# No picked table: 101 gathers, row copies shared by SyncE and ScalarE, GpSimd held near TensorE, sums turned once

### What does this kernel compute?

```python
emb = jax.vmap(lambda tab, idx: tab[idx])(tables, cat_features)      # 26 x 512 x 128
emb_btd = jnp.transpose(emb, (1, 0, 2))
wide_num = jax.nn.relu(numerical @ w_wide + b_wide)                  # 512 x 13 @ 13 x 1
linear_output = jnp.sum(emb_btd, axis=1) + wide_num
x = jnp.concatenate([numerical, emb_btd.reshape(512, 26 * 128)], axis=1)
x = jax.nn.relu(x @ W1 + b1)                                         # 3341 x 256
x = jax.nn.relu(x @ W2 + b2)                                         # 256 x 128
return jax.nn.sigmoid(x @ W3 + b3 + linear_output)                   # 512 x 128
```

### What does the change do?

Table 12 is gathered like the others, so GpSimd has 101 gathers, and the pieces, the comparisons and the picking matmuls are gone. SyncE fetches samples 0 to 63 of tile (0, 2) and all of (0, 3); ScalarE fetches samples 64 to 127 of (0, 2) and all of (0, 1), no longer four rows after each half. Before a half, GpSimd waits until TensorE has turned the half six (LEAD) and more before it. W1 comes in six pieces: two at the start, the others each ahead of 32 of SyncE's rows. At the end of the body the four chunks of the running sum are turned back at once, and the late tiles are then added to the turned sums in PSUM as they were gathered. The row numbers of tile (1, 0) take one step fewer.

```diff
-BY_SYNC = [(0, 2), (0, 3)]
-BY_SCALAR = [(0, 1)]
+
+BY_SYNC = [(0, 2, 0, 64), (0, 3, 0, 128)]
+BY_SCALAR = [(0, 2, 64, 128), (0, 1, 0, 128)]
+LEAD = 6
 REGS = 32
-ROWS_A_STEP = 4
-PICK_TABLE = 12
-PICK_RING = 6
-PICK_PIECE = 4
-W1_CUTS = [0, 2, 8, 17, 26]
+ROWS_A_PIECE = 12
+PIECES_AHEAD = 4
+W1_CUTS = [0, 2, 6, 11, 16, 21, 26]
+W1_AHEAD = 2
...
-    OTHERS = [t for t in range(1, T) if t not in LATE_TABLES and t != PICK_TABLE]
+    OTHERS = [t for t in range(1, T) if t not in LATE_TABLES]
     PARTS = [(t, q) for t in OTHERS[:-4] for q in range(2)] + [(0, 0)]
-    PARTS += [(t, q) for t in OTHERS[-4:-1] for q in range(2)] + [(0, 1)]
-    PARTS += [(t, q) for t in OTHERS[-1:] for q in range(2)]
+    PARTS += [(t, q) for t in OTHERS[-4:] for q in range(2)] + [(0, 1)]
     LAST = len(PARTS)
-    assert HALF == 2 and LAST == (BODY - 1) * 2 and PARTS[0][1] == 0 and PARTS[1][1] == 1
-
-
-    PICK_PARTS = (2, LAST - 8)
-    PICK_END = LAST - 7
+    assert HALF == 2 and LAST == BODY * 2 and PARTS[0][1] == 0 and PARTS[1][1] == 1
...
-            return total[c % 2][:, 0:D]
+            return total[c % 2][:, c // 2 * D:(c // 2 + 1) * D]
...
-            for i, loaded in enumerate(w1_loaded):
+
+            def load_w1(i):
                 lo, hi = W1_CUTS[i], W1_CUTS[i + 1]
                 sp.dma_start(w1[:, lo:hi, :], W1[NUM + lo * D:NUM + hi * D, :].rearrange("(t d) n -> d t n", d=D)
-                             ).then_inc(loaded, 16)
-
-
+                             ).then_inc(w1_loaded[i], 16)
+
+            for i in range(W1_AHEAD):
+                load_w1(i)
+
+
+
+            cuts = iter(range(W1_AHEAD, len(w1_loaded)))
             sp.wait_ge(bytes_ready, 1)
-            for t, c in BY_SYNC:
-                for lo in range(0, P, REGS):
+            for t, c, first, behind in BY_SYNC:
+                for lo in range(first, behind, REGS):
+                    for i in itertools.islice(cuts, 1):
+                        load_w1(i)
                     regs = load_places(sp, t, c, lo)
                     for i in range(REGS):
-                        fetch_row(sp, regs[i], t, c, lo + i)
+                        fetch_row(sp, regs[i], t, c, lo + i, fetched[t, c, first])
...
+            for i, part in enumerate(PARTS):
+                if i > LEAD and by_pool(i):
+                    gp.wait_ge(turned, i - LEAD)
+                for t, c in tiles(i):
+                    if (t, c) == (1, 0):
+                        gp.wait_ge(next_steps, 3)
+                        gather(1, 0, next_row[:, :], gathered[i])
+                    elif (t, c) != (0, 0) and not rows_apart(t, c):
+                        if (t, c) == (1, 2):
+                            gp.wait_ge(rows_ready, 1)
+                        gather(t, c, column(t, c), gathered[i])
...
-            for i in range(LAST):
-                if i + 1 < LAST:
-                    turn_part(i + 1)
-                for j in blocks(i):
-                    pick_block(j)
-                if i + 1 < LAST:
-                    sum_part(i)
-                if i == PICK_PARTS[0] - 1:
+            for i in range(LAST - 1):
+                turn_part(i + 1)
+                sum_part(i)
+                if i == 1:
...
-            def begin_total(c):
-
-                pe.wait_ge(late_added, (c + 1) * LATE)
-                if c >= 2:
-                    pe.wait_ge(y_ready, c - 1)
-                nc.tensor.matmul(total_of(c), sum_chunk(c), ident[:, :], start=True, stop=False, skip_group_check=True)
+            def begin_totals():
+
+
+                pe.wait_ge(added, LAST)
+                for c in range(CH):
+                    mm = nc.tensor.matmul(total_of(c), sum_chunk(c), ident[:, :], start=(c < 2), stop=False,
+                                          skip_group_check=True)
+                mm.then_inc(totals_begun, 1)
...
+                    begin_totals()
                 else:
+                    if c >= 2:
+                        layer3(c - 2)
                     sum_tile(n - 1)
-                    begin_total(c - 1)
-                if c >= 2:
-                    layer3(c - 2)
+                sum_tile(n)
                 turn_tile(n + 1)
-                sum_tile(n)
-                if 1 <= c < CH - 1:
+                if c >= 1:
                     layer2(c - 1)
             sum_tile(TILES - 1)
-            layer2(CH - 2)
             layer2(CH - 1)
             layer3(CH - 2)
-            begin_total(CH - 1)
             layer3(CH - 1)
...
             def add_tile(n):
+
                 c, g = divmod(n, LATE)
-                dve.wait_ge(late_copied, n + 1)
-                if n == 0:
-                    dve.wait_ge(added, LAST)
-                else:
+                dve.wait_ge(totals_begun, 1)
+                if c >= 2:
+                    dve.wait_ge(y_ready, c - 1)
+                if n > 0:
                     dve.wait_ge(late_added, n)
-                nc.vector.tensor_tensor(sum_chunk(c), late_turn(n), sum_chunk(c), ALU.add).then_inc(late_added, 1)
+                dve.wait_ge(late_gathered[n], 16)
+                nc.vector.tensor_tensor(total_of(c), total_of(c), emb[:, LATE_TABLES[g], c, :], ALU.add
+                                        ).then_inc(late_added, 1)
...
-            places = [(t, c, b) for t, c in BY_SCALAR for b in range(P)]
-            regs = []
-            for i in range(LAST):
-                act.wait_ge(turned, i + 1)
-                if i < PIECES:
-                    load_piece(act, i)
-                for t, c, b in places[i * ROWS_A_STEP:(i + 1) * ROWS_A_STEP]:
-                    if b % REGS == 0:
-                        regs = load_places(act, t, c, b)
-                    fetch_row(act, regs.pop(0), t, c, b)
+            for t, c, first, behind in BY_SCALAR:
+                for lo in range(first, behind, REGS):
+                    regs = load_places(act, t, c, lo)
+                    for i in range(REGS):
+                        fetch_row(act, regs[i], t, c, lo + i, fetched[t, c, first])
+                    del regs
```

More of the change, by code:

```diff
@@ L1 @@
+import itertools
 from contextlib import ExitStack
@@ L35, in build @@
     ROW = D * 4
-    PER = V // P
-    REST = V - PER * P
-    BLOCKS = PER + 1
     HALF = CH // 2
     HW = HALF * P
-    PIECES = PER // PICK_PIECE + 1
-    assert 0 < REST <= P and PER % PICK_PIECE == 0
     assert LATE == 2 and B == CH * P and D == P and H2 == P and KH == 2 and T * CH <= P and W1_CUTS[-1] == T
-    assert all(t == 0 for t, c in BY_SYNC + BY_SCALAR)
-    OTHERS = [t for t in range(1, T) if t not in LATE_TABLES and t != PICK_TABLE]
+    APART = {(t, c) for t, c, lo, hi in BY_SYNC + BY_SCALAR}
+    assert APART == {(0, 1), (0, 2), (0, 3)}
+    OTHERS = [t for t in range(1, T) if t not in LATE_TABLES]
     PARTS = [(t, q) for t in OTHERS[:-4] for q in range(2)] + [(0, 0)]
-    PARTS += [(t, q) for t in OTHERS[-4:-1] for q in range(2)] + [(0, 1)]
-    PARTS += [(t, q) for t in OTHERS[-1:] for q in range(2)]
+    PARTS += [(t, q) for t in OTHERS[-4:] for q in range(2)] + [(0, 1)]
     LAST = len(PARTS)
-    assert HALF == 2 and LAST == (BODY - 1) * 2 and PARTS[0][1] == 0 and PARTS[1][1] == 1
-    PICK_PARTS = (2, LAST - 8)
-    PICK_END = LAST - 7
+    assert HALF == 2 and LAST == BODY * 2 and PARTS[0][1] == 0 and PARTS[1][1] == 1
     def tiles(i):
@@ L62, in tiles @@
         return [(t, q + 2 * j) for j in range(HALF)]
-    def blocks(i):
-        lo, hi = PICK_PARTS
-        return range((i - lo) * BLOCKS // (hi - lo), (i + 1 - lo) * BLOCKS // (hi - lo)) if lo <= i < hi else range(0)
     def rows_apart(t, c):
[L69 to L76, removed]
+        return (t, c) in APART
+    assert PARTS[0] == (1, 0)
     def by_pool(i):
@@ L124, in build @@
         next_neg = sb("next_neg", [P, 1])
-        next_sum = sb("next_sum", [P, 1])
         next_row = sb("next_row", [P, 1], I32)
@@ L160, in build @@
         y = sb("y", [P, CH, D])
[L164 to L171, removed]
         first_layer = [[bank(f"first_layer{k}_{q}") for q in range(2)] for k in range(KH)]
@@ L176, in build @@
         idx_bank, num_bank = total
-        pick_bank, pick_row = total
         wide_cols, vec_place = total[0][:, 0:CH], total[0][:, CH:CH + KH + 2]
@@ L198, in build @@
         bytes_ready = sem("bytes_ready")
[L199 to L209, removed]
+        fetched = {(t, c, lo): sem(f"fetched{t}_{c}_{lo}") for t, c, lo, hi in BY_SYNC + BY_SCALAR}
         num_turned = sem("num_turned")
@@ L223, in build @@
         late_gathered = [sem(f"late_gathered{n}") for n in range(TILES)]
+        totals_begun = sem("totals_begun")
         late_turned = sem("late_turned")
@@ L238, in build @@
         SMALL = 7
[L240 to L245, removed]
-            else:
-                eng.dma_start(block_rows[0:REST, PER, :], tables[PICK_TABLE, PER * P:V, :]).then_inc(blocks_loaded[i], 16)
         def load_places(eng, t, c, lo):
@@ L252, in load_places, with fetch_row @@
             return regs
```

(93 more changed lines are left out.)

### What does the profiler show before the change?

One profiled execution on the slowest core, in us unless ns is written; L12 is line 12 of the kernel. 1 busy time (PEld: TensorE's weight loads), 2 busy tenths in 40 slices (PEclk: granted clock), 3 DMA queues, 4 the chain that ended last, 5 costly groups with the idle time before them and its releaser, 6 DMA issues.

```text
span 235.9 us, 2252 instructions
## 1 busy us (share of the span) xinstructions
PE 126.2 (54%) x476; PEld 82.6 (35%) x476; DVE 76.9 (33%) x182; ACT 6.2 (3%) x18; POOL 93.1 (39%) x106
## 2 busy tenths in 40 slices
PE   2638200059000700060002719999999999999695
PEld 0415100034000300030002206666666666667594
DVE  3150000033000200110003018677667666845352
ACT  0200000000000000000000000000000000000052
POOL 5777777777777777777771000000000000000000
PEclk9999999999855555575555667999999999999999
DMA  5997613565545443362422003400000000000001
GB/s 150 331 262 170 106 47 51 52 47 103 54 61 45 103 57 48 52 97 54 52 54 63 5 2 93 138 9 4 4 5 4 2 2 1 2 6 2 1 13 34
DMA packets 11244, 14.06 MB, mean 60 GB/s; under 512 B 3308, under 2 KB 8015, under 8 KB 11231
## 3 DMA queue, kind: packets, MB, share of 16 engines
q0 software_dynamic: 3104, 6.36, 20.7%
q1 hardware_dynamic: 4768, 3.80, 5.4%
q10 hardware_dynamic: 3359, 3.76, 5.2%
HBM read 13.65 MB, written 0.26 MB: 59 GB/s over the span
## 4 chain that ended last, share of the span: by engine, by line
SPq 57%; issue 34%; PE 5%; DMA 1%; DVE 1%; ACT 0%; DVEq 0%
SPq L256 50%; SPq L251 7%; PE first_layer L358 1%; PE first_layer L421 1%; DMA first_cat<-in_r_cat_features 1%; PE first_layer L436 1%; PE total L444 1%; DMA emb<-in_L_rec_tables 0%; PE total L431 0%; PE turn L412 0%; PE turn L344 0%; ACT y L642 0%; PE total L320 0%; DVE row_idx L503 0%; DVE cat_row L495 0%
## 5 line engine op out<-in xcount | busy, mean ns | idle before, releaser
L299 POOL DMA_INDIRECT emb<-in_L_rec_tables,row_idx x95 | 89.7, 944 | 29.0 <-issue 29.0
L358 PE MATMUL first_layer<-emb_t,w 128*128 128x256 f32 x184 | 54.4, 423 | 68.2 <-issue 61.3
L358 PEld LDWEIGHTS first_layer<-emb_t,w 128*128 128x128 f32 x184 | 37.6, 212 | 94.4 <-issue 81.8
L369 PE MATMUL total<-hot,block_rows 128*128 128x512 f32 (+1 forms) x98 | 53.8, 656 | 24.8 <-issue 24.8
L546 DVE COPY emb_t<-turn 128x256 f32<-128x256 f32 x46 | 19.4, 422 | 105.4 <-remote 78.3
L526 DVE TENSOR_SCALAR hot<-total,row_no 128x512 f32<-128x512 f32 x49 | 35.3, 742 | 0.0
L369 PEld LDWEIGHTS total<-hot,block_rows 128*128 128x128 f32 (+1 forms) x98 | 17.5, 211 | 32.0 <-issue 32.0
L344 PE MATMUL turn<-ident,emb 128*128 128x128 f32 x92 | 20.3, 304 | 9.0 <-DMA emb<-in_L_rec_tables,row_idx 5.5
L344 PEld LDWEIGHTS turn<-ident,emb 128*128 128x128 f32 x92 | 13.9, 156 | 16.3 <-DMA emb<-in_L_rec_tables,row_idx 6.6
L553 DVE TENSOR_TENSOR emb_sum<-turn,emb_sum 128x256 f32<-128x256 f32 x44 | 18.3, 415 | 0.0
L533 DVE TENSOR_SCALAR wide<-total,b_sb 128x4 f32<-128x4 f32 x1 | 0.2, 222 | 31.6 <-issue 31.6
(11 more groups left out here) (54 smaller groups left out, 34.2 us busy)
## 6 DMA issues: line engine op xcount, KB each, us to landing
emb<-in_L_rec_tables SPq DMA_DIRECT2D x256, 0.5 KB
block_rows<-in_L_rec_tables ACTq DMA_DIRECT2D x12, 256.0 KB, 2.9
w<-in_L_rec_W SPq DMA_DIRECT2D x2, 1152.0 KB
emb<-in_L_rec_tables ACTq DMA_DIRECT2D x128, 0.5 KB
emb<-in_L_rec_tables,row_idx POOLq DMA_INDIRECT x95
w<-in_L_rec_W SPq DMA_DIRECT2D x1, 768.0 KB
w<-in_L_rec_W SPq DMA_DIRECT2D x1, 256.0 KB
pick_cat<-in_r_cat_features ACTq DMA_DIRECT2D x1, 256.0 KB
```

Of the source, the lines that this page charges most:

```text
L299: nc.gpsimd.indirect_dma_start(emb[:, t, c, :], None, rows, bass.IndirectOffsetOnAxis(ap=index, axis=0)).then_inc(landed, 16)
L358: mm = nc.tensor.matmul(first_half(k, q), w1[:, t, chunk(k)], emb_t[:, i % SLOTS, :], start=False, stop=False, skip_group_check=True)
L369: mm = nc.tensor.matmul(pick_bank[:, :], block_rows[0:n, j, :], hot[0:n, j % PICK_RING, :], start=(j == 0), stop=(j == PER))
```

### How long did it take before?

| | us |
|---|---|
| median of three runs | 236.61 (236.02 to 236.94) |
| the profiled execution, timed | 237.66 |
| its span in the profile | 235.9 |
| TensorE busy | 126.2 |
| VectorE busy | 76.9 |
| GpSimd busy | 93.1 |

### Faster or slower?

Faster: a run takes 20.1% less time than it did.

The median after is 189.39 us (187.53 to 189.66, five runs) against 236.61 us before (236.02 to 236.94, now five runs): the ratio is 0.7993, with a 95% interval of 0.7952 to 0.8034. The profiled execution took 189.04 us, its span is 187.1 us.

The account below looks back on a forecast made before the run. SyncE's single-row copies were taken to bound the kernel: GpSimd done at 135 us, 128 remaining rows 51 us, to 186 us, last half and tail 16 us, making 202 us. Predicted 203 us, between 176 and 236 us.

Parts of the forecast that it names:

- What bounds the kernel: SyncE's single-row copies: some 2 us each for about 64 rows, then 32 in about 12.8 us; TensorE is no bound.
- six as the forecast has it: On GpSimd, six more gathers of 944 ns with 0.30 us between them, so 101 take 126 us.
- Fewer rows on SyncE: SyncE's queue has 192 rows, not 256: 64 out by 135 us, the other 128 take 51 us, to 186 us.
- The limit on GpSimd: GpSimd's stops: one at a weight piece behind SyncE's rows costs a little, partly given back by faster rows.
- Slow issue tied to running gathers: SyncE's queue steps take 0.7 us while gathers run; assumed, not shown, as SyncE stayed slow some 15 us after.
- The strongest counter-case: TensorE's stalls of 20 us and more stay; GpSimd has some 75 gathers left at 140 us; end 250 us; slower: 0.21.
- The sum: Without stops GpSimd is done at 135 us, SyncE's rows at 186, last half and tail 16 us more: 202 us.
- The tail: After SyncE's last row, the last half and the tail take 16 us, as before the change.

### Why was the prediction right in direction and range, and 14 us too high?

**What bounds the kernel: right.** The forecast named SyncE's single-row copies, 2 us a row while gathers run and 0.4 us after, and not TensorE. With the picked table's 53.8 us of matmuls and 35.3 us of comparisons gone but SyncE still at 256 rows and no limit on GpSimd, the kernel took 246.12 us, 9.5 us more than the 236.6 of before, and TensorE waited 36.6 us for SyncE's last rows. Removing that work alone gave nothing, and the gathers that replace it held the slow stretch on by 5 us. They are four, 97 before and 101 after, and not six as the forecast has it. This does not show that the removal could be left out beside the other steps: before the change TensorE waited only 2.5 us for the last row, so rows that come much sooner would have found it still at work. No run has the limit and the picked table together.

**Fewer rows on SyncE: right, and worth 24.5 us.** Without the limit, moving 64 rows to ScalarE brought 246.1 to 221.6 us; with the limit, 208.6 to 189.4, which is 19.3 us. The Trainium skill, in "DMA: Bandwidth & Descriptors", section "Issuing engines are not separate DMA queues", says that starting transfers from several engines saves only the issuing time, usually small beside the transfer. This case's runs agree on what is saved, as the copies stayed the same. They do not agree on small: a row of 512 B landed in 1.2 us, but beside running gathers SyncE issued one only every 2.1 us (66 in 138 us), and the issuing set the end.

**The limit on GpSimd: the step that failed.** The forecast took stops of GpSimd for an accident of late weight pieces, costing a little and giving part of it back. The limit (GpSimd waits until TensorE has turned the half six before) is the main cause of the outcome: without it the kernel took 221.61 us, with it 189.39, so it gives 32.2 of the 47.2 us. The 24.5 us of the moved rows and the 9.5 us lost by the rest make up the sum. The stops came from the limit itself: 11 waits for TensorE's signals, 23.3 us in all. They moved the last gather from 129.5 to 149.4 us, and in return 321 row copies and not 115 were out by 146 us, as in each stop, and in the few us behind it, many steps of the queue take 0.23 and not 0.7 us. With the limit at two halves, 365 rows were out by then and the kernel took 181.12 us.

**Slow issue tied to running gathers: right, and more widely so.** The forecast called this open, as SyncE stayed slow some 15 us after the last gather. Taking the limit off brought the slow steps back, so the tie is shown; the slow 16 us behind the last gather came back with it. The strongest counter-case, that TensorE's stalls come from elsewhere and stay, which gave 250 us, was wrong: with no row copies at all the stalls were there as long as gathers ran, and with stops TensorE's longest wait for no named cause shrank from 24.2 to 10.7 us.

**The sum: errors against each other.** The 202 us were added up for GpSimd without stops: gathers from 9 to 135 us, quick rows from then on, the last row at 186, a tail of 16. Such a kernel took 221.61 us. Its gathers started at 3.6 and ended at 129.5 us, sooner than forecast; but the slow steps went on to 145.9 us, a delay that the forecast had seen in the kernel before and left out of its sum. SyncE had 55 rows out by then and not 64, the last row landed at 201.6, and the tail took 18.5. That is 18.6 us more than the 203 us forecast, and the stops that the sum left out took 32.2 off again. So it is luck that 189.4 us lay within 176 to 236 us and only 14 below the middle: two errors of opposite sign met.

**The tail: 2.5 us too low.** One part is the clock. TensorE had idled 10.2 us for the last row; the granted clock was 0.55 from 160 to 170 us and 0.50 up to 174 us, and four matmuls took 1.92 us there, against 1.03 us before, where picked blocks kept TensorE busy and the clock was 1.00. A smaller part is the new end of the body: from the first sigmoid to the end of the span it takes 8.4 us and not 7.7, at a granted clock of 1.00 in both.

### What carries over to other kernels?

Where GpSimd issues indirect gathers without a pause, look at what TensorE sends to others and at each step of the SyncE and ScalarE queues: a step at 0.7 us, or VectorE waiting long for a turn already begun, is a sign that the run of gathers is too long. Short stops of GpSimd, tied to the consumer, cost less here than they gave; try several lengths, as two halves beat six by 8 us here. And before removing work from an engine that looks full, ask what ends beside it: 89 us of busy time on two engines gave nothing by itself, as the rows ended last.

### What did the runs show of the hardware?

While gathers run back to back, one every 1.25 us, other engines learn late of TensorE's work: in the run with no row copies VectorE went on 31 us after the start of a turn. TensorE went on within 0.5 us of the start of VectorE's copy, and GpSimd, made to wait for the gathers' own landings, was held for 1.4 us at most, or 3.6 with a gap of unnamed cause. Steps of SyncE and ScalarE are stretched from 0.23 or 0.03 to 0.7 us. The delay outlasts the gathers: after runs of ten and 21 of them a signal of TensorE came 2.2 and 4.2 us behind the last (in the kernel with the limit, at 51.9 and 33.8 us), after a run of about a hundred the delay went on for 11 to 16 us, with the DMA engines idle meanwhile (0.00 busy from 140 to 150 us in the run without row copies).

Without a limit the halves came every 16.8 us, alike at a granted clock of 1.00 and of 0.50, so TensorE's speed has no part in it. Of each half TensorE sends two signals, one behind the turns and one behind the matmuls. Before the change, where TensorE sent one or two more signals for picked blocks in a half, they came every 22.5 or 28.1 us, that is 5.6 us more for each. An estimate from these three distances is one of TensorE's signals in 5.6 us; at that pace two signals take 11.2 us and not 16.8, so 5.6 us of each half stay unexplained.

What the engines share there is open. The Trainium skill, in "DMA: Bandwidth & Descriptors", section "Why a DMA increments its semaphore by 16 and not by 1", says that for a transfer on fewer than 16 DMA engines the issuing sequencer itself writes the increments that are missing. A path for such writes that gathers crowd would fit slow row copies and slow signals alike, but no run here separates it: register moves of SyncE, behind which the kernel sets no semaphore, took 0.7 us as well.
